# Linear attention redone: values with a ones column in padded copies, heads summed by the products, states of 144 columns, division by tokens

## The chip, the cores and the metric

One Trainium2 chip, all eight cores in one launch. The metric is the device time of the slowest core in microseconds. Each core computes half of the output rows of one of four sequences; the first layer, which holds the change, is computed in full by each core, without traffic between cores.

## The reference, cut to what matters

The first layer mixes window attention and linear attention. The change touches linear attention alone (16 heads of 8 channels, chunks of 128 positions, causal inside a chunk, a state carried between chunks):

```python
q = jax.nn.elu(q * np.float32(E ** (-0.5))) + np.float32(1.0001)
k = jax.nn.elu(k) + np.float32(1.0001)
def step(carry, inp):
    S, z = carry
    qi, ki, vi = inp
    A = jnp.einsum('bhce,bhde->bhcd', qi, ki) * tril
    num = jnp.einsum('bhce,bhef->bhcf', qi, S) + jnp.einsum('bhcd,bhdf->bhcf', A, vi)
    den = jnp.einsum('bhce,bhe->bhc', qi, z) + A.sum(-1)
    o = num / (den[..., None] + 1e-06)
    S = S + jnp.einsum('bhce,bhcf->bhef', ki, vi)
    z = z + ki.sum(2)
    return ((S, z), o)
out = out.transpose(1, 0, 3, 2, 4).reshape(b_, l_, d_)
return out @ Wo + bo
```

Its result and that of window attention are projected and added; a norm and an MLP follow. Beside it, on the same input, runs a first feed-forward part (a hidden layer of 512, gelu, norm), and then a second layer with full attention.

## The kernel before, in words

A core holds 1024 positions as T = 8 chunks of 128 (P). Every engine has its instruction list written out by hand; semaphores order them. PSUM is four pairs of banks (`pair0` to `pair3`, banks 0 to 7). Everything is float32; the trace counts each float32 product as two records.

The stages of the first layer, in order:

- **Ahead of the window.** Projections fill q, k and v. VectorE builds the features `kf` and `qf` (L961) and copies the values into `vaug` (L972, with room for a ones column, for window attention) and `val` (L976, plain, for linear attention). TensorE transposes `kf` to `ktok`, waits for the values, turns 16 products of zeros (`turn`, which keep it busy), multiplies `ktok` by `val` for seven chunks at once (job `kv`), waits until VectorE has masked them to the heads' own blocks (L979, into `tmp`), and turns 50 more products of zeros between the waits for the stacked q and k, which come by DMA.
- **Window attention** (L1226 in helper `mm`): 32 units (8 blocks of 4). Per unit TensorE makes scores for the row maxima, VectorE takes the maxima (L1010, L1011), TensorE makes the transposed scores, ScalarE takes exponentials (L689), TensorE multiplies by `vaug` in four column groups of 32, which sums over keys and leaves the denominators in the ones column. `beside_window` puts VectorE work of linear attention between the units: seven sums of states (L986, L992), one running sum of `kf` over all 1024 positions (L996) and its product with `qf` (L998).
- **The seam.** The window's results are transposed to token order (L1410), and VectorE divides them (`divide`, L1032 to L1039, into `tmp`). TensorE makes the denominators of linear attention from the product above (job `den`), and the inter-chunk part from the states (job `inter`), both 1024 wide.
- **Linear attention**, a loop over chunks. TensorE: scores of a chunk for all 16 heads (`lin_a`, four products of 512 columns, in row groups of 32, into banks 0 to 3; the queries are masked to one head of four by GpSimd, L536), two products of the hidden layer (`hid`, for chunks 0 to 3), then values of the chunk before (`lin_pv`, four of 32x512). The scores of the next chunk wait for all four evacuations. VectorE: four causal evacuations (`lin_evac`, L1065), a reciprocal of the denominators (L1091), and `lin_extract`: each product of 512 columns holds four heads' worth for every channel, so it masks (`pick`, L1047), sums over the four (L1071), adds the inter-chunk part (L1074) and multiplies by the reciprocal (L1076). ScalarE takes gelu and later squares of the hidden layer. The norm of the hidden layer (L1110) stands between the evacuations of the last chunks.
- **Behind the loop.** TensorE transposes the window's result (`attT`), projects both (`sumT`), transposes a quarter of the hidden layer (`fT_0`) and multiplies by `Wo` (`mixed`); VectorE reads it in L1116. From there to the end nothing is changed.

```python
mm(bank(6 + m % 2)[ch, :], val[:, m, 32 * g:32 * g + 32],
   am[(4 * m + g) % 8][:, :, :].rearrange("p j r -> p (j r)")).then_inc(lin_pv.sem, 1)
```

is a chunk's value product for a group of four heads: 32 channels by four heads' scores of 128 queries.

## Time and profile before

| | us |
|---|---|
| median of 3 runs | 514.21 (513.23 to 514.84) |
| the profiled execution | 512.68 |
| its span, core 7 (slowest) | 510.9 |
| spans of the eight cores | 500.5 to 510.9 |
| PE busy / DVE / ACT / POOL | 414.1 / 305.1 / 231.5 / 188.1 |
| chain that ended last, by engine | PE 57%, DVE 22%, ACT 7% |

The profiled execution took 1.8 us more than its span: what lies around the first and last instruction. Core 7 carries the times below unless another core is named. PE is TensorE, DVE VectorE, ACT ScalarE, POOL GpSimd. A `pair` in a row is PSUM; the names `work`, `probs`, `s` and `x` are the tensors that hold features and states (`work`), masked scores (`probs`), and masked queries (`s`, `x`, `gate`).

### The profile page before, as it was taken

The numbers are of one execution on the slowest core, as the hardware profiler recorded it, in microseconds if no ns is written. First come the engines' busy times: TensorE is split into PE (matmuls) and PEld (weight loads), VectorE is DVE, ScalarE is ACT, GpSimd is POOL, SyncE is SP. The second block draws the span as 40 slices with busy tenths as digits, with TensorE's granted clock in tenths as the row PEclk, the third lists the DMA queues.
The fourth block names the chain that finished last, engine by engine and source line by source line (L and its number), as shares of the span: only waits on it lengthen the run. The fifth ranks groups of instructions, "written<-read, shape, count | busy, mean of one in ns | idle before, by whom it ended". The sixth has DMA issues, their size and how long they took to land.

```text
span 510.9 us, 7601 instructions; the slowest of 8 cores (500.5 to 510.9 us)
## 1 busy us (share of the span) xinstructions
PE 414.1 (81%) x3027; PEld 299.2 (59%) x3027; DVE 305.1 (60%) x519; ACT 231.5 (45%) x414; POOL 188.1 (37%) x124
## 2 busy tenths in 40 slices
PE   0496898999996453587855879998998999999985
PEld 0265665666661110157454658886786778778875
DVE  4253777356157768738763376665566666766653
ACT  1260033345542121053511456764767776755663
POOL 6672000000001000017958980593001994797000
PEclk9999987579999865688995799999999999999999
DMA  7013300000054000000000000000000000000000
GB/s 215 18 42 101 107 1 1 1 2 3 2 153 96 1 0 0 1 1 1 0 1 1 0 0 2 1 0 1 0 3 1 0 1 1 1 1 0 1 2 21
DMA packets 6130, 10.02 MB, mean 20 GB/s; under 512 B 1296, under 2 KB 4432, under 8 KB 5712
## 3 DMA queue, kind: packets, MB, share of 16 engines
q1 hardware_dynamic: 5520, 8.34, 6.4%
q10 hardware_dynamic: 576, 1.20, 1.0%
q8 instruction: 24, 0.39, 0.3%
q14 instruction: 10, 0.08, 0.1%
HBM read 6.13 MB, written 0.26 MB: 13 GB/s over the span
## 4 chain that ended last, share of the span: by engine, by line
PE 57%; DVE 22%; ACT 7%; issue 6%; POOL 6%; DMA 1%; DVEq 0%; ACTq 0%; POOLq 0%
PE pair L1226 48%; PE pair L1568 5%; DVE probs L1065 2%; DVE pair L1010 2%; ACT probs L760 2%; POOL fp_w L601 1%; DVE red L1071 1%; DVE wmax L1011 1%; POOL st L487 1%; DVE tmp L878 1%; PE pair L1578 1%; DMA xs<-x 1%; ACT L760 1%; PE pair L1253 1%; ACT pt_hi L768 1%
## 5 line engine op out<-in xcount | busy, mean ns | idle before, releaser
L1168 DVE TENSOR_TENSOR pt_lo<-pair,pt_hi 128x512 fp32r<-128x512 f32 x80 | 53.8, 689 | 41.1 <-ACT pt_hi L768 41.1
L768 ACT ACTIVATE pt_hi<-pair 128x512 fp32r<-128x512 f32 x80 | 46.1, 597 | 50.7 <-PE pair L1568 50.7
L1151 DVE TENSOR_REDUCE nm<-pair 128x1 f32<-128x1024 f32 (+1 forms) x64 | 52.3, 817 | 12.0 <-PE pair L1226 12.0
L760 ACT ACTIVATE probs<-pair,nm 128x1024 f32<-128x1024 f32 (+1 forms) x64 | 50.7, 793 | 8.5 <-DVE nm L1151 8.4
L1226 PE MATMUL pair<-pt_hi,vhl 128*128 128x256 f32 (+2 forms) x128 | 49.6, 404 | 2.6 <-DVE pt_lo L1168 2.6
L1226 PE MATMUL pair<-x_hi,y_hi 128*128 128x512 f32 x96 | 41.6, 433 | 9.9 <-DVE y_lo L1145 5.4
L536 POOL TENSOR_TENSOR x<-work,cst 128x512 f32<-128x512 f32 x3 | 3.1, 1040 | 119.6 <-PE pair L1226 116.2
L689 ACT ACTIVATE probs<-pair 128x1024 f32<-128x1024 f32 x28 | 28.7, 1025 | 38.5 <-PE pair L1226 38.5
L1568 PE MATMUL pair<-cst,probs 128*128 128x128 f32 x320 | 45.3, 272 | 0.9 <-DVE hh L1188 0.9
L601 POOL TENSOR_SCALAR fp_w<-fp_a 128x704 f32<-128x704 f32 (+2 forms) x20 | 43.2, 2159 | 1.8
L585 POOL TENSOR_TENSOR fp_a<-fp_a,qsc 128x704 f32<-128x704 f32 (+2 forms) x4 | 5.9, 1484 | 96.8 <-DVE qsc L902 55.1
L1226 PE MATMUL pair<-pt_lo,vhl 128*128 128x256 f32 (+2 forms) x128 | 40.7, 323 | 0.0
L1568 PEld LDWEIGHTS pair<-cst,probs 128*128 128x128 f32 x320 | 37.7, 140 | 2.2 <-issue 1.1
L1226 PE MATMUL pair<-x_lo,y_hi 128*128 128x512 f32 x96 | 34.7, 361 | 0.0
L1226 PE MATMUL pair<-x_hi,y_lo 128*128 128x512 f32 x96 | 34.7, 361 | 0.0
L1010 DVE COPY_PREDICATED pair<-cst,pair 128x512 f32<-128x512 int32 x28 | 19.4, 692 | 24.8 <-issue 24.8
L1226 PEld LDWEIGHTS pair<-pt_hi,vhl 128*128 128x128 f32 x128 | 24.4, 191 | 8.2 <-DVE pt_lo L1168 4.3
L1065 DVE TENSOR_TENSOR probs<-pair,cst 128x512 f32<-128x512 f32 x32 | 20.9, 673 | 13.0 <-PE pair L1226 13.0
L1226 PEld LDWEIGHTS pair<-x_hi,y_hi 128*128 128x128 f32 x96 | 18.4, 191 | 15.5 <-ACT probs L760 5.3
L1226 PEld LDWEIGHTS pair<-pt_lo,vhl 128*128 128x128 f32 x128 | 24.3, 190 | 4.0 <-issue 3.3
L1226 PE MATMUL pair<-negm,ones_r 32*128 32x256 f32 (+1 forms) x128 | 26.1, 401 | 0.2 <-DVE wmax L1011 0.2
L1226 PE MATMUL pair<-qst,kst 32*128 32x128 f32 x240 | 24.2, 277 | 0.0
(268 smaller groups left out, 968.7 us busy)
## 6 DMA issues: line engine op xcount, KB each, us to landing
wts<-wtab SPq DMA_DIRECT2D x1, 1216.0 KB, 12.6
hw<-head_w SPq DMA_DIRECT2D x1, 1024.0 KB, 7.1
wo<-wo_t SPq DMA_DIRECT2D x2, 512.0 KB, 12.5
qst<-q_hi SPq DMA_DIRECT2D x8, 96.0 KB, 2.3
kst<-k_hi SPq DMA_DIRECT2D x8, 96.0 KB, 2.3
cst<-ctab ACTq DMA_DIRECT2D x1, 523.0 KB, 8.2
xs<-x SPq DMA_DIRECT2D x1, 512.0 KB, 5.8
wv<-wv_t SPq DMA_DIRECT2D x1, 512.0 KB, 10.0
```

The lines of the kernel that those rows point to most:

```text
L487: pool.tensor_tensor(dst, src, mhalf[:, :], ALU.pow).then_inc(rstd_out.sem, 1)
L585: flink(pool.tensor_tensor(b3(fa_), b3(fa_), scale(1), ALU.mult))
L601: flink(pool.tensor_scalar((fz0 if n == 3 else fz1)[:, 0:size], fa_, op, None, ALU.is_gt))
L689: act.activation(p[:, :, :, :].rearrange("p a h q -> p (a h q)"), S.rearrange("p a h q -> p (a h q)"), ACT.Exp, scale=WIN_SCALE)\
L760: act.activation(pb[i % 2][:, P_AT[j]:P_AT[j] + WIDTH[j]], scores_of(j), ACT.Exp, bias=nm1[:, i % 2, j:j + 1], accum_out=dn1[:, i % 2, j:j ...
L768: act.activation(pt_hi[n % NPT][:, P:5 * P], t_bank(p, g), ACT.Copy).then_inc(t_hi, 1)
L1010: link(dve.copy_predicated(S[:, :, P:2 * P], bcm(cst[:, C_JGT:C_JGT + P].bitcast(I32), 4), before))
L1065: dve.tensor_tensor(am[s % 8][:, :, :], bank(s % 4).rearrange("p (j r) -> p j r", j=GH), bcm(cst[:, C_KLE:C_KLE + P], GH), ALU.mult).then_ ...
L1151: dve.tensor_reduce(nm1[:, i % 2, j:j + 1], scores_of(j), X, ALU.max, negate=True).then_inc(s_max, 1)
L1168: dve.tensor_tensor(pt_lo[n % NPT][:, P:5 * P], t_bank(p, g), pt_hi[n % NPT][:, P:5 * P], ALU.subtract).then_inc(t_lo, 1)
L1226: return pe.matmul(o, lhsT, rhs, start=start, stop=stop, **kw)
L1568: ins = pe.transpose(t_bank(p, g)[:, at:at + P], pb[p % 2][:, P_AT[j] + kb * P:P_AT[j] + (kb + 1) * P], ident)
```

## The change

- `val` gets a ninth column of ones per head (GpSimd); four padded copies `vlin` (ScalarE, four copies after GpSimd has zeroed them in z0 to z3) hold one head of each group of four in its own columns of a block of 32. The value products of a chunk become 16 of 32x128 per chunk instead of four of 32x512: the four heads of a group add up in PSUM, the denominators come with them, and the inter-chunk part is added by eight products of a state (27 and 9 columns per group) in the same bank. `lin_extract`, `den`, `inter`, the running sum and the reciprocals per chunk go.
- The state's products move from ahead of the window into the chunk loop: one product of 144 columns per chunk (`chunk_state`), masked and added by VectorE (`add_state`). The 16 turned products and the drain ahead of the window go.
- Of the four score banks VectorE evacuates three; ScalarE copies the fourth, GpSimd zeroes it above the diagonal (`affine_select`).
- ScalarE evacuates a chunk's values (256 columns). Behind the loop TensorE transposes them to token order (16), VectorE divides by tokens (`divide_linear`), TensorE transposes back (8, job `linT`), ScalarE copies, and then the half of `sumT` that needs them runs.
- The hidden layer's norm now stands behind both divisions. Chunk 0's scores go ahead of the window's transposes.

```diff
-                def beside_window(s):
...
-                        link(dve.tensor_copy(state[:, 1, :], tmp[:, 0, :]))
...
-                        dve.tensor_tensor(state[:, n, :], state[:, n - 1, :], tmp[:, n - 1, :], ALU.add)\
-                           .then_inc(state_step.sem, 1)
...
-                        link(dve.tensor_tensor_scan(z0[:, :], kf[:, :], kf[:, :], 0.0, ALU.add, ALU.bypass))
...
-                        dve.tensor_tensor(z2[:, :], z0[:, :], qf[:, :], ALU.mult).then_inc(feat.sem, 1)
...
-                begin("kv")
-                turn(16, jflat("kv")[:, 0:2 * P])
-                drained(pe, b, "ktok")
                 drained(pe, b, "v1")
-                for n in range(T - 1):
-                    ins = mm(jtiles("kv")[:, n, :], ktok[:, n, :], val[:, n, :])
-                end(ins)
-                drained(pe, b, "kv")
                 turn(10, bank(6)[:, 0:2 * P])
...
+                for n in range(T):
+                    pool.wait_ge(*lin_copy(b, n + 1))
+                    a = am[(4 * n + 3) % 8]
+                    pool.affine_select(a, a, pattern=[[0, GH], [1, P]], base=0, channel_multiplier=-1,
+                                       compare_op=ALU.is_ge, fill=zero_reg).then_inc(lin_zeroed.sem, 1)
+                    if n + 3 < T:
+                        mask_queries(n + 3)
...
+                def linear_scores(n):
+                    pe.wait_ge(*qfm_ready(b, n + 1))
+                    if n:
+                        pe.wait_ge(*lin_am(b, 3 * n))
+                        pe.wait_ge(*lin_copy(b, n))
...
+                def linear_values(n):
+                    pe.wait_ge(*lin_am(b, 3 * n + 3))
+                    pe.wait_ge(*lin_zeroed(b, n + 1))
...
+                    for u in range(4):
+                        at = C if u == 3 else 0
+                        for g in range(4):
+                            ins = mm(bank(6 + n % 2)[32 * g:32 * g + 32, at:at + C], vlin[u][:, n, g, :],
+                                     am[(4 * n + g) % 8][:, u, :], start=(u == 0), skip_group_check=True)
+                    if n:
+                        for at, lo, w in ((0, 0, 27), (C, 27, 9)):
+                            for g in range(4):
+                                s = 36 * g + lo
+                                ins = mm(bank(6 + n % 2)[32 * g:32 * g + w, at:at + C], state[:, n - 1, s:s + w],
+                                         qf[:, n * P:(n + 1) * P], start=False, skip_group_check=True)
...
+                for n in range(T + 1):
+                    if 0 < n < T:
+                        linear_scores(n)
                     for t in range(2 * n, min(2 * n + 2, T)):
+                        hidden(t)
+                    if n < T - 1:
+                        chunk_state(n)
+                    if n:
+                        linear_values(n - 1)
...
+                def divide_linear(h):
+                    dve.wait_ge(*lin_tr(b, h + 1))
...
+                    link(dve.reciprocal(rdn[:, ts, :, :], rdn[:, ts, :, :]))
+                    for u in range(4):
...
+                    ins.then_inc(lin_tok.sem, 1)
...
+                divide_linear(0)
+                divide_linear(1)
+                dve.wait_ge(*hid_sq(b, 1))
...
+                dve.wait_ge(*rstd_out(b, 3))
+                for t in range(T):
+                    dve.tensor_scalar(hid[:, t, :], hid[:, t, :], hst[:, 1, t:t + 1], hst[:, 4, t:t + 1],
+                                      ALU.add, ALU.mult).then_inc(hid_norm.sem, 1)
```

The order on two engines, at the places the prediction speaks of. TensorE in the loop, chunk 3, before (`x1`, `s0` are masked queries, `work` the keys, `wts,xnT` the hidden layer, `probs,val` the values of the chunk before):

```order
L1226 MATMUL pair0<-x1,work 128x512 x2
L1226 MATMUL pair1<-x1,work 128x512 x2
L1226 MATMUL pair2<-wts,xnT 128x512 x2
L1226 MATMUL pair3<-probs,val 32x512 x4
L1226 MATMUL pair0<-s0,work 128x512 x2
L1226 MATMUL pair1<-s0,work 128x512 x2
```

The same chunk in the changed kernel:

```order
L1239 MATMUL pair0<-x1,work 128x512 x2
L1239 MATMUL pair1<-x1,work 128x512 x2
L1239 MATMUL pair2<-wts,xnT 128x512 x2
L1239 MATMUL pair3<-val,work 128x144
L1239 MATMUL pair3<-probs,work 32x128 x16
L1239 MATMUL pair3<-work 27x128 x4
L1239 MATMUL pair3<-work 9x128 x4
```

Between the hidden products and the values stands one product for the state; the values are 16 narrow products and eight of the state.

VectorE in the loop, before, from the last evacuations of one chunk to the output of the one before:

```order
L1065 TENSOR_TENSOR probs<-pair,cst 128x512 x3
L1091 RECIPROCAL work<-work 128x128
L1065 TENSOR_TENSOR probs<-pair,cst 128x512
L1047 TENSOR_TENSOR probs<-pair,cst 128x512
L1071 TENSOR_REDUCE red<-probs 128x128
L1074 TENSOR_TENSOR red<-red,work 128x128
L1076 TENSOR_TENSOR linT<-red,work 128x128
```

In the changed kernel, from chunk 6 to the first division by tokens:

```order
L1102 TENSOR_TENSOR probs<-pair,cst 128x512 x3
L1093 TENSOR_TENSOR kv_in<-pair,cst 128x144
L1094 TENSOR_TENSOR work<-work,kv_in 128x144
L1102 TENSOR_TENSOR probs<-pair,cst 128x512 x3
L1072 TENSOR_SCALAR rdn<-pair 128x16x3
L1073 TENSOR_SCALAR rdn<-pair 128x16
L1074 RECIPROCAL rdn<-rdn 128x64
L1077 TENSOR_TENSOR xaT<-pair,rdn 128x16x8 x4
```

Three evacuations and two small operations per chunk are left of nine; the division has moved behind the loop.

## Rows read from the trace of the kernel before

**Rows 1.** Core 7, two stretches: us, busy us of each engine, granted clock, DMA.

```profile
82.00:108.00 26.00, 26.00 (x250) 16.52 (x246) 11.08 (x27) 9.23 (x11) 0.00 (x0) 0.50 0.01 2
145.00:227.00 82.00, 49.76 (x230) 18.59 (x223) 54.94 (x107) 17.94 (x40) 6.86 (x6) 0.75 0.17 39
```

**Rows 2.** Chain of waits, one chunk of linear attention (start us, us, what).

```profile
196.56 2.10 PE pair L1226 x8
...
203.01 0.30 DVE red L1074
...
204.45 1.19 PE pair L1226
```

**Rows 3.** Chain of waits, window attention: a block at each clock level.

```profile
93.23 13.87 PE pair L1226 x128
...
116.92 8.05 PE pair L1226 x128
```

**Rows 4.** Timeline ahead of the window scores (start us, us, engine, instruction).

```profile
42.09 1.92 PE L1226 MATMUL pair<-spin 128*128 128x256 bf16 x16 [3.04 <-DVE val L976]
...
46.76 5.63 PE L1226 MATMUL pair<-spin 128*128 128x256 bf16 x50 [1.19 <-DVE tmp L979]
...
52.32 0.44 PE L1226 MATMUL pair<-kst,qst 32*128 32x128 f32 x4
```

**Rows 5.** Timeline, the running sum over positions and TensorE behind it.

```profile
76.66 2.28 DVE L996 TENSOR_TENSOR_SCAN work<-work 128x1024 f32<-128x1024 f32 x1
...
80.45 0.38 PE L1226 MATMUL pair<-kst,qst 32*128 32x256 f32 x2 [1.51 <-DVE wmax L1011]
```

**Rows 6.** Timeline, TensorE: window values, linear scores, hidden products.

```profile
143.47 0.65 PE L1226 MATMUL pair<-probs,work 128*32 128x128 f32 x16
...
154.99 1.14 PE L1226 MATMUL pair<-s,work 32*128 32x512 f32 x8 [1.53 <-DVE probs L1065]
...
156.06 1.98 PE L1226 MATMUL pair<-wts,xnT 128*128 128x512 f32 x4
```

**Rows 7.** Timeline, VectorE: starts of the two divisions of window attention.

```profile
146.35 0.46 DVE L1032 RECIPROCAL rdn<-pair 128x48 f32<-128x48 f32 x1 [15.91 <-PE pair L1410]
...
148.20 0.45 DVE L1032 RECIPROCAL rdn<-pair 128x48 f32<-128x48 f32 x1
```

**Rows 8.** Groups by line, 143.5 to 219 (count, busy us, mean ns, idle).

```profile
L1065 DVE TENSOR_TENSOR probs<-pair,cst 128x512 f32<-128x512 f32 x32 | 20.9, 673 | 13.0 <-PE pair L1226 13.0
...
L1110 DVE TENSOR_SCALAR big<-big,hst 128x512 f32<-128x512 f32 x8 | 4.0, 530 | 0.0
...
L536 POOL TENSOR_TENSOR s<-work,cst 128x512 f32<-128x512 f32 x2 | 2.1, 1040 | 14.9 <-PE pair L1226 14.9
```

**Rows 9.** Chain of waits, weight scales on VectorE inside the loop.

```profile
177.59 1.14 DVE qsc L896
...
179.90 0.04 DVE qsc L902
```

**Rows 10.** Timeline, GpSimd operations, and VectorE beside one of them.

```profile
12.55 1.66 POOL L487 TENSOR_TENSOR st<-st,mhalf 128x8 f32<-128x8 f32 x1 [3.66 <-DVE st L882]
...
20.04 1.57 POOL L500 TENSOR_SCALAR linT<-wts,half 128x512 f32<-128x512 f32 x1 [2.28 <-DVEq L936]
...
33.02 2.36 POOL L527 TENSOR_TENSOR xa<-xn,row 128x1024 f32<-128x1024 f32 x1
...
33.40 3.07 DVE L961 SCALAR_TENSOR_TENSOR work<-work 128x1024 f32<-128x1024 f32 x1 [2.38 <-ACT work L659]
...
37.52 1.21 DVE L961 SCALAR_TENSOR_TENSOR work<-work 128x1024 f32<-128x1024 f32 x1
```

**Rows 11.** Timeline, core 0: window values end, the mixed result is read.

```profile
137.26 1.97 PE L1410 MATMUL pair<-cst,num 128*128 128x128 f32 x16
...
221.89 1.22 DVE L1116 TENSOR_TENSOR s<-pair,xa 128x1024 f32<-128x1024 f32 x1 [8.21 <-PE pair L1226]
```

**Rows 12.** Core 0's span and mean granted clock.

```profile
core 0: 505.4 us, clock 0.910
```

More of the change, by code:

```diff
@@ L66 @@
      ("v0", "v", 2), ("v1", "v", 3),
-     ("ktok", "a", 0), ("kv", "v", 3),
-     ("den", "v", 2), ("inter", "a", 3),
-     ("attT", "a", 1), ("sumT", "a", 0), ("fT_0", "a", 1), ("mixed", "v", 2), ("fT_1", "a", 3), ("fT_2", "a", 0), ("fT_3", "a", 1),
+     ("ktok", "a", 0),
+     ("attT", "a", 2), ("linT", "a", 3), ("sumT", "a", 0), ("fT_0", "a", 1), ("mixed", "v", 2), ("fT_1", "a", 3), ("fT_2", "a", 0), ("fT_3", "a", 1),
      ("ffn", "a", 3), ("hT", "a", 2)]
@@ L551, in _ @@
                             .then_inc(win_cut.sem, 1)
-                for n in range(3, T):
-                    mask_queries(n)
+                for n in range(T):
[5 more added lines that the diff above has]
+                        mask_queries(n + 3)
                 rstd(b, 2, hst[:, 4, :], hst[:, 3, :])
@@ L722, in _ @@
                 act.activation(winT, jflat("attT"), ACT.Copy).then_inc(by_a.sem, 1)
+                full("linT")
+                act.activation(linT[:, :], jflat("linT"), ACT.Copy).then_inc(by_a.sem, 1)
                 full("sumT")
@@ new lines, in _ @@
+                for n in range(T):
+                    for g in range(3):
+                        dve.wait_ge(*lin_a(b, 4 * n + g + 1))
+                        if n >= 2:
+                            dve.wait_ge(*lin_pv(b, n - 1))
+                        dve.tensor_tensor(am[(4 * n + g) % 8], bank(g).rearrange("p (j r) -> p j r", j=GH),
+                                          bcm(cst[:, C_KLE:C_KLE + P], GH), ALU.mult).then_inc(lin_am.sem, 1)
+                    if n == 0:
+                        for h in range(2):
+                            divide(h)
+                    if n < T - 1:
+                        add_state(n)
+                    if n == 4:
@@ new lines, in _, with token_major @@
+                for i in range(NU - 3, NU):
+                    pe.wait_ge(*win_exp(b, i + 1))
+                def token_major(at, blocks):
+                    for n, w in enumerate(blocks):
+                        for k in range(2):
+                            ins = pe.transpose(flat(at)[:, (2 * n + k) * C:(2 * n + k + 1) * C], w[:, k, :], ident)
+                    return ins
+                def linear_scores(n):
[4 more added lines that the diff above has]
+                    for g in range(4):
+                        rows = slice(32 * g, 32 * g + 32)
+                        mm(bank(g), kf[rows, n * P:(n + 1) * P],
+                           qfm[n % 3][rows, :, :].rearrange("p j r -> p (j r)")).then_inc(lin_a.sem, 1)
@@ L1458, in _ @@
                 end(ins)
-                pe.wait_ge(*lin_out(b, T))
+                pe.wait_ge(*lin_am(b, 3 * T))
+                pe.wait_ge(*lin_copy(b, T))
+                pe.wait_ge(*lin_num(b, 4))
+                token_major(0, [lnum[0][:, n, :, :] for n in range(4)]).then_inc(lin_tr.sem, 1)
+                pe.wait_ge(*lin_num(b, 8))
+                token_major(1, [lnum[1][:, n, :, :] for n in range(4)]).then_inc(lin_tr.sem, 1)
+                begin("linT")
+                for t in range(T):
+                    if t % 4 == 0:
+                        pe.wait_ge(*lin_tok(b, t // 4 + 1))
+                    ins = pe.transpose(jtiles("linT")[:, t, :], ltok[:, t, :, :].rearrange("p a c -> p (a c)"), ident)
+                end(ins)
                 begin("sumT")
@@ L1463, in _ @@
                     at = slice(a * 512, (a + 1) * 512)
-                    o = jflat("sumT")[:, at]
-                    mm(o, wts[:, W_PA:W_PA + C], winT[:, at], stop=False)
-                    ins = mm(o, wts[:, W_OS:W_OS + C], linT[:, at], start=False)
+                    mm(jflat("sumT")[:, at], wts[:, W_PA:W_PA + C], winT[:, at], stop=False)
+                drained(pe, b, "linT")
+                for a in range(2):
+                    at = slice(a * 512, (a + 1) * 512)
+                    ins = mm(jflat("sumT")[:, at], wts[:, W_OS:W_OS + C], linT[:, at], start=False)
                 end(ins)
```

250 lines of the change are left out of this document (116 added, 134 removed).

## The prediction

> **What bounds the kernel now.** I read the cores first, then the chain of waits through the stage that the change rewrites, then the timeline of its two ends, then the granted clock of stretches. The stage runs on core 7 from 145 to 227: 82 us in which TensorE is busy 49.8 and VectorE 54.9, at a mean granted clock of 0.75 [rows 1]. The chain through one chunk of the loop goes from the scores, 2.10 us at half clock, through VectorE to the next scores, 7.89 us later [rows 2]; behind the last evacuation TensorE waits for VectorE (1.53 at one such place [rows 6]). So between two scores VectorE sets the pace with nine operations, and TensorE, which stands idle, is then granted half clock. Two other places matter. Ahead of the window TensorE turns zeros and waits for the state product's drain, from 42.09 to 46.76, before the 50 turned products that it makes anyway [rows 4]. Inside the window TensorE sets the end and VectorE is behind it, but a running sum of 2.28 on VectorE is followed by a wait of 1.51 of TensorE [rows 5], and directly behind it stand 26 us, 82 to 108, at a clock of 0.50 though TensorE is busy in all 26.00 of them [rows 1]. A block of the window costs 13.87 there and 8.05 at full clock [rows 3].
>
> Core 7 is the slowest, core 0 has 505.4 [rows 12]. Core 0 ends the window at 137.26, has no such stretch, and needs 84.6 from there to the read of the mixed result at 221.89 [rows 11]. Both have to be summed, since a gain that only core 7 gets leaves core 0 as the end.
>
> **Ahead of the window.** Removed: 16 turned products, seven state products, their drain. From 42.09 the 50 turned products can begin at once instead of at 46.76: 4.7 us [rows 4]. The stacked q and k still come by DMA; the first scores would then start at 47.6. Added: four fills of 1024 columns on GpSimd as soon as the features are there, which nobody in front of the window waits for, and four ScalarE copies of 288 columns in a time when ScalarE has nothing to do until the window's first maxima. If a fill held up VectorE as GpSimd's addition did (3.07 for an operation that takes 1.21 otherwise [rows 10]), 1.9 of the 4.7 would be lost; I take 4.7 and keep 2.8 as the other end.
>
> **In the window.** The running sum goes and with it the wait behind it: 1.5 [rows 5]. Seven state sums go, of some 0.30 each, as the addition of the same width takes [rows 2]; between 0 and 2.1, I take 1.0, since VectorE leads the chain only in the first blocks. Together 2.5. Late next is TensorE itself, which is the bound of the window. On core 7 the stretch at half clock follows directly on the wait that goes; with it goes 26 x (1 - 8.05/13.87) = 10.9 [rows 1, 3].
>
> **The stage at full clock.** The seam: scores 1.1 [rows 6], three evacuations of 0.65 [rows 8], two divisions of 1.85, from start to start [rows 7], and a gap: 6.9. The transposes and the first hidden products lie beside that. Then, chunks 1 to 3, TensorE has work all the time: scores 1.1, two hidden products 2.0 [rows 6], the state product 0.3 (144 of 512 columns of one hidden product), 16 value products, and from chunk 1 on eight of the states. Eight products of this shape took 0.65 to the very end of the last [rows 6]; I take 0.55 in a row. That gives 4.5 + 5.05 + 5.05 = 14.6. Chunks 4 to 6 have no hidden products: TensorE 1.1 + 0.3 + 1.65 = 3.05, against scores and evacuations 1.1 + 2.0 with two handovers = 3.3, so 9.9. In chunk 5 the weight scales, 2.3 on VectorE [rows 9], add 1.8; the last chunk needs scores, evacuations and values, 4.8. Sum 16.5. Behind the loop: window transposes 1.0, the first eight transposes 1.0 (16 took 1.97 [rows 11]), two divisions by tokens of 2.2 (as above, with two small additions), the sum for the norm 0.2, its power on GpSimd 1.7 [rows 10], a handover, eight operations of 0.53 [rows 8], then `fT_0` 1.0 and `mixed` 2.0: 15.7. The norm of the hidden layer lay between evacuations before and had its cover there; now it stands in the open and costs 6.3, of which TensorE's way through `linT` and `sumT`, 5.4 at full clock, hides all but 0.9. The whole stage is 6.9 + 14.6 + 16.5 + 15.7 = 53.7.
>
> **The stage at half clock.** Products take twice as long (scores 2.10 [rows 2] against 1.14 [rows 6]): seam 9.8, chunks 1 to 3 28.9, chunks 4 to 7 6.0 x 3 + 7.4 = 25.4, the end 20.8; sum 84.9. There TensorE sets the pace, and it has more to do than before. So what the clock does decides more than any operation. The stretch has 0.75 now [rows 1], half of its time at each level; with the same share the new stage takes 2/(1/53.7 + 1/84.9) = 65.8.
>
> **GpSimd.** `affine_select` over 128x512 isn't in the trace. The nearest rows of the same width are 1.04 for a masking product [rows 8] and 1.57 for a comparison [rows 10]; I take 1.6. It follows ScalarE's copy and has the next chunk's scores and state product as cover (3.4 at least); at nothing or 1.6 the stage is the same. With the mask of a later chunk GpSimd then has 2.6 a chunk, under the 3.3 of VectorE.
>
> GpSimd's addition started at 33.02 and took 2.36; VectorE's operation with two SBUF inputs, issued at 33.40, ended at 36.47, 1.1 after it, where the same operation alone takes 1.21 [rows 10]: it seems to have waited to the end. The six state additions of the new loop read SBUF twice, too. If each met a GpSimd operation of 1.57 and waited it out in full, the stage would be 9.4 longer, 492; I take none of it, since what follows the addition is TensorE's value product, which comes 1 us or more later. The Trainium skill, SBUF — State Buffer, section SBUF: two separate sides, says that the pair of ports is locked for a whole instruction by whichever of GpSimd and such a VectorE operation starts first; by that rule the 492 is the end of this term, and the row at 33.40 agrees with it.
>
> **The sum.** Core 0: 505.4 - 4.7 - 2.5 - (84.6 - 65.8) = 479.4. Core 7: 510.9 - 4.7 - 2.5 - 10.9 - (82.0 - 65.8) = 476.6. Core 0 ends last; with the 1.8 around the span this is 481.2, against 512.68 of the profiled execution. The median of the runs lies 1.5 above that execution; so **483**.
>
> **Rivals.**
> - *The clock stays up.* With TensorE busy nearly all of the loop, it might be granted full clock throughout: 53.7 instead of 65.8, 12.1 less: 471. For it: idle TensorE comes before each fall here [rows 5, 6]. Against it: 26 us of an always busy TensorE at 0.50 [rows 1], and gaps of some 2 us remain at the seam, behind the weight scales and at the divisions. The Trainium skill, TensorE: Matmul & The Clock Gate, section What's actually happening, says that the throttled state is the default and activity releases it; by that rule this is the outcome, and the stretch from 82 to 108 disagrees.
> - *The window keeps its slow stretch on some core*, set off by another gap: 476.6 + 10.9 on core 7, 491.
> - *Half clock through the whole stage.* 84.9 on core 0: 502. Then the stage gains nothing, and only the two earlier places are left.
> - *GpSimd becomes the bound, slower than before.* Values of a chunk wait for the zeroing of its fourth group. GpSimd prices can be far from a column's: 8 columns of a power took 1.66 [rows 10]. From about 9 us per `affine_select` its chain of eight, with five masks, eats up all gains; at 10 us the stage takes some 105, and the kernel 522. Against it: every operation of 512 columns took 1.0 to 1.6.
> - *It gains much less than it says*, since several of the above meet: 513 to 516.
>
> **How the numbers follow.** Forecast 55% (476 to 489), clock up 17%, slow stretch kept 13%, half clock 9%, nothing gained 2%, GpSimd 4%. The range 468 to 499 takes in the first three and leaves out the last three and a little below. A change under 0.3%, 1.5 us, can't be told from none in this kernel. Faster 0.94, same 0.02, slower 0.04.
>
> **What would show it.** In the profile after: first window scores near 47.6; no running sum and no wait of 1.5 near 76; a window at full clock from some 64 on; loops of 3.3 to 6 us between scores with 3 evacuations; the stage from the window's transposes to the mixed result in 54 to 85, by clock; the norm's eight operations in one row behind the divisions; `affine_select` at 1 to 2 us. It is wrong if the span is carried by GpSimd, if a chunk's scores are more than 7 us apart in the second half of the loop, or if the slowest core has a block of the window at 13.9.

## The result, and the profile after

| | us |
|---|---|
| time of the changed kernel, median of 10 runs | 478.66 (474.86 to 479.88) |
| the kernel before, 10 runs on the same chip | 513.9 |
| ratio | 0.932 (0.929 to 0.935) |
| the profiled execution after | 479.65, span 477.9 (core 5) |

The ratios, and the times of the experiments further down, are of executions in which neither die was over 1% longer than the other at a lower clock and which took at most 1.5% more than the fastest.

The kernel is 35 us faster; the forecast was 483, in a range of 468 to 499. That the number is near says little about its terms, as the cores show. Of the profile after, the cores:

```profile
core 0: 465.9 us, clock 0.961
core 1: 463.3 us, clock 0.961
core 2: 473.8 us, clock 0.936
core 3: 465.9 us, clock 0.961
core 4: 464.5 us, clock 0.960
core 5: 477.9 us, clock 0.932
core 6: 466.1 us, clock 0.960
core 7: 471.7 us, clock 0.942
```

Five cores end at 463 to 466, three at 472 to 478, and these three have the lower clock. The next table cuts each core's span at three points of its trace: the window's first scores, the window's transposes to token order, and VectorE's read of the mixed result (us; before, then after).

| core | first scores | window | stage | behind it | span |
|---|---|---|---|---|---|
| 0 | 55.3, 51.8 | 82.0, 78.8 | 84.6, 51.7 | 283.5, 283.6 | 505.4, 465.9 |
| 1 | 54.9, 49.0 | 81.9, 78.5 | 84.6, 49.4 | 284.2, 286.4 | 505.6, 463.3 |
| 2 | 54.0, 49.5 | 87.1, 88.3 | 80.3, 49.4 | 287.9, 286.6 | 509.3, 473.8 |
| 3 | 52.4, 50.6 | 91.8, 79.3 | 82.1, 49.4 | 283.6, 286.6 | 509.9, 465.9 |
| 4 | 52.8, 49.6 | 79.6, 78.5 | 84.5, 49.5 | 283.6, 287.0 | 500.5, 464.5 |
| 5 | 52.1, 48.2 | 93.0, 93.8 | 82.0, 49.5 | 283.7, 286.4 | 510.7, 477.9 |
| 6 | 51.5, 51.2 | 92.9, 78.4 | 82.0, 49.5 | 283.8, 287.0 | 510.1, 466.1 |
| 7 | 52.3, 46.0 | 92.9, 88.1 | 82.0, 51.1 | 283.7, 286.5 | 510.9, 471.7 |

The stage lost 31 to 35 us on every core. The window lost 12.5 and 14.5 on cores 3 and 6, 1 to 5 on four, and nothing on cores 2 and 5. What holds core 5 back stands in its waits for other engines and copies inside the window, and in the same view of core 7 (core 1 has no such row). Columns: us in total, times, longest.

```profile
PE pair L1239 <- DMA kst<-k_lo: 2.7, 1, 2.7
PE pair L1341 <- DVE probs L1038: 1.5, 1, 1.5
```

```profile
PE pair L1239 <- DMA kst<-k_lo: 3.1, 1, 3.1
```

The wait for `kst<-k_lo` is new; the trace of before has no wait of TensorE on a copy there. The scores of the third block (unit 8) need the second part of the stacked queries and keys, 24 copies of 96 KB one behind the other on SyncE's queue. The change starts the window earlier and leaves the copies where they are. Core 5's chain of waits shows the queue, one copy every 0.6 us, and its last landing:

```profile
43.09 0.58 SPq L438
43.71 0.58 SPq L438
...
58.70 1.51 SPq L438
60.26 2.26 DMA kst<-k_lo
...
62.65 4.55 PE pair L1239 x29
```

The stop lasts from 59.98 to 62.65, and near its end TensorE falls to 0.50. Windows of core 5, TensorE alone (us, busy, instructions, granted clock, DMA share, GB/s):

```profile
58.00:62.00 4.00, 1.98 (x24) 1.00 0.48 126
62.00:66.00 4.00, 3.35 (x28) 0.55 0.01 2
66.00:72.00 6.00, 6.00 (x62) 0.50 0.00 0
...
80.00:90.00 10.00, 10.00 (x103) 0.50 0.01 2
```

From 62.4 to 96.6, some 34 us, the clock is 1.2 GHz although TensorE is busy all the time, as in [rows 1]; only the stop ahead of it is another one. A block of the window, on the chain of core 5:

```profile
80.33 13.87 PE pair L1239 x128
```

Before, core 5 had as much time at 0.50, in two stretches, one behind the stop for the first maxima (1.55 us, ending at 59.80) and one behind the wait that follows the running sum (1.51, ending at 80.19):

```profile
61.30:68.20 6.90, 6.90 (x49) 0.51 0.01 2
81.70:109.10 27.40, 27.40 (x270) 0.50 0.01 1
```

In the stage the clock is the opposite of before. The same columns for core 5 from the transposes to the mixed result, then TensorE's timeline in three chunks (start, us, instructions):

```profile
142.00:191.50 49.50, 41.36 (x540) 1.00 0.23 57
```

```profile
161.75 1.14 PE L1239 MATMUL pair<-s,work 32*128 32x512 f32 x8
162.82 0.51 PE L1239 MATMUL pair<-val,work 128*128 128x144 f32 x2
163.27 1.08 PE L1239 MATMUL pair<-probs,work 128*32 128x128 f32 x32
164.16 0.62 PE L1239 MATMUL pair<-work 128*27 128x128 f32 x16
164.90 1.14 PE L1239 MATMUL pair<-gate,work 32*128 32x512 f32 x8
...
168.01 1.14 PE L1239 MATMUL pair<-x,work 32*128 32x512 f32 x8
...
172.88 1.14 PE L1239 MATMUL pair<-s,work 32*128 32x512 f32 x8 [1.83 <-DVE probs L1102]
```

Where [rows 2] had 7.89 us from scores to scores, there are 3.15 and 3.11 now, and TensorE has work in nearly all of them; the one gap of size, 1.83, is the weight scales' chunk. TensorE's waits for VectorE's evacuations over the stage show the same, before (core 7), then after (core 5):

```profile
PE pair L1226 <- DVE probs L1065: 30.6, 8, 5.8
```

```profile
PE pair L1239 <- DVE probs L1102: 2.3, 2, 1.8
```

Groups of the stage (line, engine, shapes, count; busy, mean ns; idle before):

```profile
L1102 DVE TENSOR_TENSOR probs<-pair,cst 128x512 f32<-128x512 f32 x24 | 15.1, 684 | 22.9 <-PE pair L1239 22.9
L1123 DVE TENSOR_SCALAR big<-big,hst 128x512 f32<-128x512 f32 x8 | 3.7, 540 | 1.8 <-POOL hst L495 1.8
L1094 DVE TENSOR_TENSOR work<-work,kv_in 128x144 f32<-128x144 f32 x6 | 2.0, 335 | 0.2
```

```profile
L567 POOL TENSOR_SCALAR_AFFINE_SELECT probs<-probs 128x512 f32<-128x512 f32 x8 | 5.1, 636 | 120.6 <-ACT probs L729 120.6
```

Of VectorE's 22.9 us of idle time ahead of the evacuations, 16.0 lie before the first one, where it waits for the window to end; 7.0 lie in the loop, less than the 13.0 of [rows 8]. That the pace has changed sides is seen in TensorE's wait, down from 30.6 to 2.3. VectorE has little slack in the new loop either, as two experiments show.

### The profile page after: what moved, and what is told of

The parts are those of the page before. It is cut to its first block, busy times and chain, and to the rows that moved or that the text cites. A ratio compares the mean times of both kernels' runs of the same rounds, so it can differ in the third digit from the quotient of the medians.

```text
span 477.9 us, 8203 instructions; the slowest of 8 cores (463.3 to 477.9 us)
## 1 busy us (share of the span) xinstructions
PE 404.3 (85%) x3321; PEld 304.8 (64%) x3321; DVE 274.1 (57%) x488; ACT 240.7 (50%) x434; POOL 197.6 (41%) x137
## 4 chain that ended last, share of the span: by engine, by line
PE 54%; POOL 13%; DVE 13%; ACT 8%; issue 5%; SPq 3%; DMA 2%; POOLq 0%; DVEq 0%; ACTq 0%
PE pair L1239 46%; PE pair L1615 4%; POOL fp_w L618 4%; SPq L438 3%; POOL fp_y L616 2%; DMA xs<-x 2%; ACT probs L795 2%; POOL st L495 1%; DVE tmp L913 1%; POOL fp_z L612 1%; ACT L795 1%; PE pair L1266 1%; PE pair L1625 1%; POOL fp_z L610 1%; ACT pt_hi L803 1%
## 5 line engine op out<-in xcount | busy, mean ns | idle before, releaser
L1164 DVE TENSOR_REDUCE nm<-pair 128x1 f32<-128x1024 f32 (+1 forms) x64 | 52.3, 817 | 14.9 <-PE pair L1239 14.9
L567 POOL TENSOR_SCALAR_AFFINE_SELECT probs<-probs 128x512 f32<-128x512 f32 x8 | 5.1, 636 | 120.6 <-ACT probs L729 120.6
L1239 PE MATMUL pair<-pt_hi,vhl 128*128 128x256 f32 (+2 forms) x128 | 49.5, 404 | 2.6 <-DVE pt_lo L1181 2.6
L1239 PE MATMUL pair<-x_hi,y_hi 128*128 128x512 f32 x96 | 42.9, 447 | 9.9 <-DVE y_lo L1158 5.4
L602 POOL TENSOR_TENSOR fp_a<-fp_a,qsc 128x704 f32<-128x704 f32 (+2 forms) x4 | 5.9, 1484 | 84.5 <-DVE qsc L937 56.6
L1102 DVE TENSOR_TENSOR probs<-pair,cst 128x512 f32<-128x512 f32 x24 | 15.1, 684 | 22.9 <-PE pair L1239 22.9
```

The lines of the kernel that those rows point to most:

```text
L1102: dve.tensor_tensor(am[(4 * n + g) % 8], bank(g).rearrange("p (j r) -> p j r", j=GH), bcm(cst[:, C_KLE:C_KLE + P], GH), ALU.mult).then_inc ...
L1164: dve.tensor_reduce(nm1[:, i % 2, j:j + 1], scores_of(j), X, ALU.max, negate=True).then_inc(s_max, 1)
L1239: return pe.matmul(o, lhsT, rhs, start=start, stop=stop, **kw)
```

## The experiments

Times vary more than in the kernel before, as the slow stretch comes on other cores in each execution; so I read the core tables as well as the medians. Of the two-queue kernel's profile only the window and the stage are used; behind them cores 4 and 5 took 8 to 10 us longer than any other. A time from one execution decides nothing and has no ratio.

| kernel | median us (executions) | ratio to before | windows | stages |
|---|---|---|---|---|
| changed | 478.66 (10) | 0.932 | 78.4 to 93.8 | 49.4 to 51.7 |
| changed, again (`repeat`) | 476.65 (3) | 0.925 | 78.5 to 92.6 | 49.4 to 51.7 |
| `two_queues` | 470.36 (5) | 0.913 | 78.4 to 79.8 | 49.4 to 51.7 |
| `fill_gaps` | 470.63 (4) | 0.913 | 79.6 to 80.6 | 49.4 to 51.7 |
| `late_window` | 473.46 (3) | 0.922 | 78.4 to 81.0 | 49.9 to 51.7 |
| `scan_back` | 482.72 (2) | 0.937 | 81.6 to 93.7 | 49.5 to 51.1 |
| `queues_fill_stat` | 468.13 (6) | 0.912 | 78.3 to 78.4 | 49.9 to 50.2 |
| `seam_fill` | 469.01 (5) | 0.911 | 78.3 to 78.4 | 48.4 to 50.0 |
| `rest_fill` | 469.06 (3) | 0.913 | 78.3 to 78.4 | 48.4 to 50.1 |
| `all_vector` | 473.6 (1) | | 79.8 to 98.6 | 53.1 to 55.3 |
| `double_evac` | 484.54 (1) | | 78.5 to 98.9 | 64.9 to 67.5 |
| `extract_cut` | 500.13 (1) | | 79.5 to 92.9 | 61.9 to 64.7 |
| `before_fill` | 508.15 (3) | 0.990 | 79.5 to 82.9 | 78.7 to 85.9 |

### The new wait, taken away

```diff
+                act.wait_ge(split_hi, 2)
+                drained(act, b, "ka")
+                for piece, src in ((0, k_hi), (1, k_hi), (2, k_lo)):
+                    for g in range(4):
+                        act.dma_start(kst[piece:P:4, g, 2 * P:L].bitcast(F32), ...
```

> The changed kernel; only the twelve second-part copies of the stacked keys go out on ScalarE's queue behind its four value copies, while SyncE's queue keeps the twelve of the queries. Theory A (TensorE's wait for the stacked pieces at the third block's scores, new because the window starts earlier, is what puts three cores into a stretch at 1.2 GHz): the copies land by 55 us instead of 60 to 62, no wait on them near 60, every core's window takes 78 to 80 us, spans 462 to 466, time 466 to 469, 0.91 of the kernel before. Theory B (the stretch does not hang on that wait): the wait is gone, but two or three cores still show a block of the window near 14 us and a window of 88 to 94; time 474 to 479. Theory C (ScalarE is late for the first exponentials because it issues copies): first exponentials and with them the window 3 to 7 us later on every core.

470.36 us, 0.913 (0.910 to 0.915). TensorE's waits in core 5's window are these two and no other:

```profile
PE pair L1348 <- DVE probs L1045: 1.5, 1, 1.5
PE pair L1246 <- DVE wmax L1032: 0.5, 2, 0.2
```

Its windows while the copies run, then one of the changed kernel's core 5:

```profile
44.00:48.00 4.00, 4.00 (x28) 0.70 0.81 201
48.00:52.00 4.00, 4.00 (x38) 1.00 0.83 250
52.00:56.00 4.00, 4.00 (x37) 1.00 0.48 148
```

```profile
48.00:52.00 4.00, 4.00 (x38) 1.00 0.58 156
```

From two queues the DMA engines are busy 0.8 of the time instead of 0.58, and move up to 250 GB/s instead of 156; the copies are in by 56. No core has the long stretch: windows of 78.4 to 79.8. Theory A's mechanism holds; its time of 466 to 469 was 1 us too low. Theory C is out. The stop of 1.5 us ahead of the first maxima is still there on all eight cores, and it costs little here: cores 1 and 6 are at 0.50 for some 3.4 us behind it, the others not at all.

### The stops filled instead

```diff
                     ring_free("M", n)
+                    if n == 0:
+                        turn(10, bank(6)[:, 2 * P:4 * P], start=False)
...
-                        pe.wait_ge(stack_in, 16 * 24)
+                        pe.wait_ge(stack_in, 16 * 20)
+                        turn(16, bank(6)[:, 2 * P:4 * P], start=False)
+                        pe.wait_ge(stack_last, 16 * 4)
```

> The changed kernel with TensorE kept busy by products of a zeroed tile in its two early stops: ten of them ahead of the first transposes of the maxima, sixteen ahead of the last four of the stacked copies. Nothing else moves, so the wait itself stays. Theory A (the stop is what lowers the clock): windows of 79 to 82 us on all cores, spans 463 to 468, time 466 to 471. Theory B (the clock falls for another reason): two or three cores keep windows of 88 to 94 and the time is 474 to 480.

470.63 us, 0.913 (0.912 to 0.914), spans 459.2 to 468.5: theory A. On core 7 of this kernel, where the copies are still late, 0.7 of the wait is left as idle time and the window takes 80.5. Core 5, in the windows in which the changed kernel fell to 0.50:

```profile
58.00:62.00 4.00, 3.87 (x42) 1.00 0.20 58
...
66.00:72.00 6.00, 6.00 (x88) 1.00 0.01 3
...
80.00:90.00 10.00, 10.00 (x173) 1.00 0.01 2
```

So it is TensorE's idle time at the stops that costs, not that the data come late. Two stops are filled at once here; that the one for the copies is the dear one follows from the kernel with two queues, which keeps the other.

### The window started late

```diff
-                turn(10, bank(6)[:, 0:2 * P])
+                turn(43, bank(6)[:, 0:2 * P])
                 for arrived, n in zip(first_in, (8, 8, 4, 4)):
```

> The changed kernel with 33 more idle products (4.6 us at 2.4 GHz) ahead of the window, so that the window starts where it did in the kernel before. Theory A (the gain at the start is partly lost in a wait for the stacked copies and in the clock behind it): first scores 4 to 5 us later, but the wait near 60 (2.7 us in the slowest core) is under 0.5, and no slow stretch: spans 464 to 469, time 468 to 471, faster than the changed kernel although its window starts later. Theory B: everything 3 to 5 us later, slowest core 480 to 483, time 481 to 484.

473.46 us, 0.922 (0.917 to 0.926), of three executions at 473.25, 473.46 and 476.88. No core waits for a copy, and windows take 78.4 to 81.0: what theory A says of the window. Its time of 468 to 471 is missed by 2 us or more. The profiled execution's slowest core took 471.4: first scores at 53.4, a window of 79.5, and a stage of 51.6 at a clock of 0.93 instead of 49.4 at 1.00; why the clock fell there on four cores isn't settled. Still it isn't slower than the changed kernel: starting the window some 3 us earlier has not paid.

### The changed kernel again

No edit.

> The changed kernel as it is, on the same chip and against the same runs of the kernel before, so that the other kernel of this call can be set against it. Theory A (the slow stretch in the window is a matter of each execution, given a stop near 60): two to five cores have a window of 88 to 94 again, though not the same ones; stage 49.4 to 51.7, time 475 to 480. Theory B (it sits on the cores that had it, 2, 5 and 7): the same three.

476.65 us, 0.925 (0.921 to 0.929). Cores 0, 1, 3, 4, 5 and 6 have the fall here, four of them with a window of 88 or over, so theory A. With the first profile that makes 16 cores:

| wait for the copies | cores | window, us |
|---|---|---|
| 1.4 to 3.8 us | 8 | 83.3, 83.8, 88.1, 88.1, 88.2, 88.3, 92.6, 93.8 |
| none, 0.8 or 1.2 | 8 | 78.4 to 79.9, and one of 88.3 |

The one is core 2 of the first profile. It never waited for a copy, only 1.2 and twice 0.2 for VectorE, and fell at about 68. So the wait goes with eight of nine slow windows, and the last hangs on something else that filling or shortening the stops also removed, or that didn't come again. It is not alone: core 0 of `extract_cut`, further down, is at 0.50 from 71.4 to 95.3 too, 11 us behind its last stop of size.

In five profiles, 23 cores wait 1.4 us or more for the copies (the changed kernel, `repeat`, `scan_back`, `all_vector`, `double_evac`):

| wait for the copies | cores | window, us |
|---|---|---|
| 1.4 to 1.9 us | 6 | 92.6 to 93.1 on four, 98.6 and 98.9 |
| 2.65 to 2.7 us | 3 | 93.7 to 93.8 |
| 2.8 to 3.4 us | 9 | 87.9 to 88.4 |
| 3.3 to 3.8 us | 5 | 83.3 to 83.8 |

From some 2.8 us on, a longer wait goes with a shorter window. Why, no run here shows; but the price of a stop does not grow with its length.

### The running sum put back

```diff
+                    if i == T + 4:
+                        link(dve.tensor_tensor_scan(tmp..., kf[:, :], kf[:, :], 0.0, ALU.add, ALU.bypass))
+                    if i == T + 5:
+                        link(dve.tensor_tensor(tmp..., tmp..., qf[:, :], ALU.mult))
```

> The changed kernel with the running sum over 1024 tokens and its product with the queries put back beside the window where they stood (their result is not used). Theory A (the prediction's: the scan stops TensorE for 1.5 us and some cores fall to 1.2 GHz behind it): a wait of 1 to 1.6 us of TensorE near 70 on every core, and four or more cores with a window of 88 or over; time 480 to 486. Theory B (the scan was no cause, the stretch comes from the earlier stop): the wait of 1 to 1.6 us comes back but the same two or three cores are slow; time 479 to 481.

482.72 us, 0.937 (0.930 to 0.943). Six cores have windows of 87 to 93.7 and the other two 81.6 and 83.0. The wait of 1.5 for the row maxima is back on cores 2, 3 and 5; on the cores already at 1.2 GHz VectorE is early enough and it doesn't show. On core 2 a second slow stretch, 79.0 to 92.6, stands behind it; cores 3 and 5 have the same wait and no stretch. By the cores, with four of 88 or over, it is nearer to theory A, though the slow ones but core 2 fell at the copies first. Its cost isn't shown: the time rests on two executions, and 0.937 can't be told from the changed kernel's 0.932 (0.929 to 0.935).

### The kernel before, its stops filled

```diff
+                    if i == 14:
+                        turn(10, bank(7)[:, 2 * P:4 * P], start=False)
                     ring_free("S", i)
...
                     ring_free("M", n)
+                    if n == 0:
+                        turn(10, bank(6)[:, 2 * P:4 * P], start=False)
```

> The kernel before, with ten idle products of TensorE at each of two stops of its window, ahead of the first transposes of the maxima (1.54 us in the slowest core) and ahead of the fifteenth unit's scores (1.51 us, the stop behind the scan). Theory A (these stops put five of its eight cores into a stretch at 1.2 GHz): windows of 79 to 82 us on every core instead of up to 93, stage 82 to 85 as it was, spans 499 to 506, time 502 to 508, 0.98 to 0.99. Theory B (in this kernel the stretch has another cause): three or more cores keep windows of 88 to 93, time 512 to 515.

508.15 us, 0.990 (0.985 to 0.995). Core 7, where [rows 1] had 0.50 from 82 to 108:

```profile
76.00:82.00 6.00, 5.68 (x89) 1.00 0.01 3
82.00:108.00 26.00, 26.00 (x428) 1.00 0.01 2
```

Six windows are at 79.5 and two at 82.9, where before five were at 87 to 93: theory A on the cause, its 79 to 82 missed by 1 us on two cores. These two, 2 and 6, are at 0.50 for some 10 us from 70 and 72, with no stop of over 0.4 us in the 10 us ahead. Which of the two filled stops sets off the long stretch isn't separated. The time is at the upper end of theory A's 502 to 508. The slowest core is now core 3: its window is 12.3 us shorter, but its first scores came at 56.8 instead of 52.4 and its stage took 85.9 instead of 82.1; on four more cores the stage grew by 1.4 to 4.7.

### Three operations less in the stage of before

```diff
-                    link(dve.tensor_reduce(red[:, :], pick(n), X, ALU.add))
-                    ...
-                    dve.tensor_tensor(linT[:, at], src[:, :], rdenT[:, at], ALU.mult)...
+                    dve.tensor_tensor(linT[:, at], bank(6 + n % 2)[:, 0:P], rdenT[:, at], ALU.mult)...
```

> The kernel before, without three of VectorE's operations per chunk of the linear attention (the mask product, the sum over four groups and the addition of the state's part: 1.99 us per chunk); the division reads the first 128 columns of the bank, so the linear attention's numerator is wrong in value and TensorE's products are all there. Theory A (VectorE's pace leaves TensorE idle, and the idle time holds its clock down): the granted clock of the stage rises from 0.72 to 0.9 or more and the stage goes from 82 to 85 down to 58 to 66, more than the 16 us taken out. Theory B (the clock stays as it is): stage 68 to 72 at a clock of 0.7 to 0.8; TensorE's work at 1.2 GHz then sets the pace. The time: 490 to 496 by A, 498 to 503 by B.

The kernel leaves out the mask, the sum over the four heads and the states' part, so its linear attention is wrong in value; TensorE's products are all there. Core 1's stage in this kernel, then in the kernel before (busy of TensorE, its weight loads, VectorE, ScalarE and GpSimd, then clock):

```profile
137.40:199.30 61.90, 43.44 (x224) 17.09 (x221) 39.15 (x84) 18.13 (x42) 6.86 (x6) 0.86 0.19 50
```

```profile
136.80:221.40 84.60, 52.17 (x226) 19.65 (x221) 54.89 (x107) 18.14 (x42) 6.86 (x6) 0.72 0.14 37
```

VectorE has 15.7 us less and the stage is 22.7 shorter; on all cores it fell to 61.9 to 64.7. The length is theory A's, the clock of 0.79 to 0.86 lies between the two. With the same products, TensorE's own busy time fell 8.7 us: that is the clock's share. The time, 499.1 to 500.8 in five executions, is in theory B's range. The slowest cores, 5 and 7, still have windows of 93; their stage is some 17 us shorter, but behind it they take 287.6 instead of 283.7.

### VectorE slowed in the changed stage

```diff
+                        link(dve.tensor_tensor(quarter[10], bank(g)..., bcm(cst[:, C_KLE:C_KLE + P], GH), ALU.mult))
                         dve.tensor_tensor(am[(4 * n + g) % 8], bank(g)...
```

> The changed kernel with each of VectorE's three evacuations of a chunk's scores done twice (the first result is not used): 24 operations of 0.68 us, 16.4 us more of VectorE in the stage, TensorE's work as it was. Theory A (idle time of TensorE in this stage lowers its clock): stretches of the stage at 1.2 GHz on most cores, stage 68 to 76 instead of 49.5. Theory B (the lighter work alone keeps the clock up): granted clock 0.97 or more, stage 61 to 66. The time: 497 to 505 by A, 490 to 495 by B.

Core 1's stage:

```profile
130.30:196.90 66.60, 47.43 (x540) 28.84 (x537) 48.22 (x110) 26.64 (x57) 12.76 (x15) 0.90 0.20 48
```

Stages of 64.9 to 67.5 at 0.82 to 0.92. The 16.4 us of VectorE came back nearly one for one: 7.0 of idle time in the loop could take some of them, and stretches at 1.2 GHz, short ones, add to them. Neither theory's numbers: length a little over B's on five cores, clock between. The four times, 484.5 to 501.0, are too far apart to decide.

### One part undone: VectorE evacuates all four banks

```diff
-                    pool.affine_select(a, a, ...)
...
-                        act.activation(am[(4 * n + 3) % 8]..., bank(3), ACT.Copy)...
...
-                    for g in range(3):
+                    for g in range(4):
                         dve.wait_ge(*lin_a(b, 4 * n + g + 1))
```

> The changed kernel with one part undone: VectorE evacuates all four banks of scores with the mask, and ScalarE's copy and GpSimd's zeroing select are gone. VectorE gets 8 operations of 0.68 us more, 5.5 us. Theory A (VectorE's share counts, the copy and the select are covered): stage 51 to 54 instead of 49.4, time 481 to 484 (against the changed kernel's 478.7). Theory B (the chain of copy and select, 0.7 and 0.64 us, is what the value products wait for last): stage 47 to 49.5, time 476 to 479.

Stages of 53.1 to 55.3, +3.7 to 5.8 for 5.5 us of VectorE, with the clock at 0.91 on five cores: theory A on the mechanism, up to 1.3 us over its range, and theory B is out. So the copy and the select cost the stage less than VectorE's fourth evacuation. The time decides nothing, as the six executions took 473.6 to 500.1.

### The way to a faster kernel

To the copies on two queues and the ten idle products ahead of the first maxima comes, in VectorE's list:

```diff
+                dve.wait_ge(*hid_sq(b, 1))
+                dve.tensor_scalar(hst[:, 3, :], hst[:, 2, :], 1.0 / FF, LN_EPS, ALU.mult, ALU.add)...
                 divide_linear(0)
                 divide_linear(1)
-                dve.wait_ge(*hid_sq(b, 1))
-                dve.tensor_scalar(hst[:, 3, :], hst[:, 2, :], 1.0 / FF, LN_EPS, ALU.mult, ALU.add)...
```

> The changed kernel with the key copies on ScalarE's queue, ten idle products in the stop ahead of the first transposes of the maxima, and the variance of the hidden layer taken before the divisions of the linear attention instead of behind them, so that GpSimd's root (1.66 us) runs beside them. Theory A: windows of 78.4 to 79.5 us, no wait of 1.5 us of TensorE ahead of the hidden layer's first transposes, stage 47.5 to 48.5 instead of 49.4; time 466 to 469, 0.905 to 0.911. Theory B (the two projections end as late as the norm, so the stage doesn't shorten): stage 49 to 50, time 468 to 471, as with the copies on two queues alone.

468.13 us, 0.912 (0.908 to 0.916), spans 458.1 to 463.1, all windows 78.3 or 78.4. But the stage stayed at 50. The wait of 1.51 ahead of the hidden transposes is gone, and the projections ahead of it fell to 1.2 GHz for a moment. Core 3 of this kernel, then of the two-queue kernel:

```profile
167.78 0.92 PE L1512 MATMUL pair<-cst,xaT 128*128 128x128 f32 x4 [0.99 <-DVE xaT L1084]
168.50 3.35 PE L1246 MATMUL pair<-num,wts 128*128 128x512 f32 x4
```

```profile
169.43 1.88 PE L1246 MATMUL pair<-num,wts 128*128 128x512 f32 x4
...
174.54 1.09 PE L1526 MATMUL pair<-cst,big 128*128 128x128 f32 x8 [1.51 <-DVE big L1130]
```

Then the stops at the divisions are filled as well:

```diff
                     if t % 4 == 0:
+                        turn(8, jflat("linT")[:, t * P:t * P + 2 * P])
                         pe.wait_ge(*lin_tok(b, t // 4 + 1))
```

> The kernel with copies on two queues, the idle products ahead of the maxima and the early variance, and now eight idle products ahead of each half of the transposes of the linear attention's rows, where TensorE waits 1.1 and 1.0 us for VectorE's divisions (not in the way of anything: both waits are longer than the eight products). Theory A (the stretch at 1.2 GHz that fell on the two projections, 3.35 us for four products instead of 1.88, hangs on these stops): granted clock of the stage 1.00, stage 47.8 to 48.6 instead of 50.0, spans 457 to 462, time 464 to 467. Theory B (the clock falls there anyway): stage 50 to 50.5, time 467 to 469.

469.01 us, 0.911 (0.907 to 0.915). On six cores theory A in the stage, 48.4 or 48.5 at 1.00, on two 49.9 and 50.0 at 0.97. The time, forecast at 464 to 467, didn't follow, since behind the stage it is 285.3 to 288.3 instead of 283.7 to 286.8.

And, behind the stage:

```diff
+                turn(60, bank(4)[:, 0:2 * P])
                 pe.wait_ge(*xn_ready(b, 4))
...
+                turn(10, bank(7)[:, 0:2 * P])
                 drained(pe, b, "x1T")
...
+                turn(4, bank(7)[:, 0:2 * P])
                 pe.wait_ge(xq_ready, 1)
                 proj_y(0)
+                turn(10, bank(7)[:, 0:2 * P])
```

> The kernel of the last call with both halves of the linear attention's transposes filled, and idle products at three more stops, behind the stage: sixty ahead of the transposes of the last layer's normed rows (TensorE idle 8.9 us), ten ahead of the product that picks the core's own queries, four and ten around the first projection of the queries. In that place the granted clock was 0.50 for 20 us on every core, in the kernel before too. Theory A (the same mechanism): granted clock 1.00 there, the part behind the stage 279 to 283 us instead of 285 to 288, spans 453 to 462, time 460 to 465. Theory B (the clock falls there whatever TensorE does, or the sixty end late): the part behind the stage 285 to 290, time 468 to 472.

469.06 us, 0.913 (0.908 to 0.919). The time is theory B's; behind the stage it is 283.0 to 287.3, between the two. On core 3, from the mixed result on, in this kernel and in `queues_fill_stat` (TensorE alone):

```profile
205.00:240.00 35.00, 28.66 (x205) 1.00 0.00 1
240.00:254.60 14.60, 11.94 (x59) 0.77 0.00 0
```

```profile
208.00:243.00 35.00, 21.91 (x108) 0.71 0.00 0
243.00:257.10 14.10, 10.63 (x66) 1.00 0.00 1
```

The long stretch at 0.50, 215.8 to 236.3 in `queues_fill_stat`, is filled away, and the second projected queries' scores stand 67.0 us behind the mixed result instead of 71.3 (239.97 - 173.0 against 248.24 - 176.9). But a new slow stretch comes directly behind them: the third projection is at 81.6 instead of 80.2. 4.4 us won and 5.7 lost again. What sets the new one off is open: a stop of 3.45 stands there in both kernels, one of 2.66 us in this one alone.

Against the changed kernel all of these are 8 to 10 us faster and can't be told from one another; the copies on two queues alone bring most of it.

## Why the prediction was right, and where it was wrong

The terms, from the profile of core 5 unless another is named:

- **Ahead of the window, 4.7.** The mean of the first scores over eight cores went from 53.2 to 49.5: 3.7, between the 4.7 and the 2.8. The step that failed is the sentence that the stacked q and k "still come by DMA": I moved the window ahead of the copies' last landing and costed that at nothing. The first part did arrive; the second, which the third block needs, did not, and that gave a wait of 2.7.
- **In the window, 2.5.** Right in kind: no running sum, no wait near 76. Undisturbed windows went from 79.6 to 78.4; the latter hold the first chunk's scores of linear attention too, 1.1, so 2.3.
- **The slow stretch goes with the scan's wait.** This is the large miss. On cores 3 and 6 it went; on core 5 two stretches, 34.3 us together, became one of 34.2. The 10.9 counted only 82 to 108; core 7 was at 0.50 from 61.5 to 68.3 too, behind a stop that stays. The long stretch mostly follows a stop of TensorE, and I had taken away one stop and made another. Two of the prediction's own signs speak against it: the slowest core has a block of the window at 13.87, and its window isn't at full clock from 64 on. The rival that the window keeps its slow stretch on some core was right in its mechanism. Its 491 came of the wrong stage term.
- **The stage, 65.8.** The other large miss, of the other sign: 50.6 on core 5 with the first scores counted in, at a granted clock of 1.00. The step that failed is the same clock share as before, 0.75. The rival with the clock up was right, with its 53.7 by parts: seam 7.2 (6.9), chunks 1 to 3 13.6 (14.6), chunks 4 to 7 15.7 (16.5), behind the loop 14.1 (15.7). The latter is shorter as the two divisions took 1.72 each (2.2) and the norm's operations 3.74 (4.2). The norm stood in the open for 1.51, not 0.9. The Trainium skill, TensorE: Matmul & The Clock Gate, section What's actually happening, has activity releasing the throttle; this stage agrees, at 1.00 on six cores (0.93 and 0.97 on cores 0 and 7), and core 5's 34 us at 0.50 with TensorE busy throughout do not.
- **VectorE sets the pace of the old loop.** Shown: TensorE waited 30.6 us for its evacuations, and 15.7 us less of VectorE shortened the stage by 22.7 on core 1. In the new loop TensorE waits 2.3, but 16.4 us more of VectorE lengthened it by 15.5 to 18: the two engines are close to each other there.
- **`affine_select`, 1.6.** It took 0.64, and without the copy and the select the stage wasn't shorter but longer; its rival at 522 is out.
- **The lock between GpSimd and VectorE, none taken.** Right: the six state additions took 0.335 on average, none waited out a GpSimd operation. The 492 is out.
- **Behind the stage, no change.** On cores 1 and 3 to 7 it is 2.2 to 3.4 us longer than it was. On core 3 a stretch at 1.2 GHz, 248.5 to 255.2, stands some 70 us on that wasn't there before; at half clock its 6.7 us hold 3.4 of work at full clock. What sets it off is open. This term was put at nothing.
- **The sum.** The slowest core: first scores 48.2, window 93.8, stage 49.5, behind 286.4, together 477.9. The forecast took core 0: 50.6, 79.5, 65.8, 283.5, together 479.4. The window is 14 us worse, the stage 16 better. They cancel by luck: two rivals, the clock that stays up and the slow stretch that is kept, came true together, with opposite signs. Without the new wait it would have come out at some 470, as the kernel with two queues did, at the lower end of the range.

## What to carry to other kernels

When a stage is started earlier, take every queue that it depends on, with the time of its last landing, not only that of the first data. Price a stop of TensorE not by its own length but by what may follow: a wait of 2.7 us went with a window 15 us longer, waits of 3.3 to 3.8 us with 5. Where the engine that sets a loop's pace isn't TensorE, its operations count one for one here, and idle TensorE lost clock on top; idle products in a known wait are a cheap test for it, but check what comes behind, since the gain can be given back 10 us later.

## What the hardware showed that I had not expected

- TensorE, busy without a gap, was held at 1.2 GHz for some 34 us behind a stop of 2.67 us. Longer stops went with shorter stretches: windows of 92.6 to 98.9 behind 1.4 to 1.9 us, of 83.3 to 83.8 behind 3.3 to 3.8.
- Stretches of 24 us at 1.2 GHz also came some 11 us behind the last stop of size, on core 2 of the changed kernel (stop of 1.25) and core 0 of `extract_cut` (1.54).
- Ten products of a zeroed tile in a stop of 1.54 us and sixteen in the one for the copies were enough to have 2.4 GHz through the whole window on all eight cores.
- One issuing queue moved its copies of 96 KB one every 0.6 us (156 GB/s, DMA engines 0.58 busy); two queues together up to 250 GB/s at 0.83.
- `affine_select` over 128x512 on GpSimd took 0.64 us, less than its masking product of the same width, 1.04.
